# Softplus summed by TensorE alone, one scan input moved to PSUM, and other places in the queues of a Macaron-Mamba kernel

### What is the reference?

```python
dt = softplus(dt_raw @ dt_proj_w.T + dt_proj_b)      # (l, 256)
dA = exp(einsum('bld,dn->bldn', dt, -exp(A_log)))    # 16 states n for each of 256 channels
dBx = (dt * x)[..., None] * B[:, :, None, :]
h = dA_t * h + dBx_t                                 # scan over the 256 tokens
y = einsum('bdn,bn->bd', h, C_t)
...
x = x + 0.5 * ffn(layernorm(x))                      # silu(gate) * up, then down; FP4 blocks
x = x + attn(layernorm(x))                           # conv, silu, the scan above, gate z, out_proj
x = x + 0.5 * ffn(layernorm(x))
```

### What was edited?

State (1,1) leaves the SBUF buffers for the two PSUM banks, which then hold twelve states of a sequence, and its exponential goes between those of (4,0) and (3,1). 1 + e goes to SBUF (sp_one) and TensorE adds five terms, -(1+e), 1 (a product of a row of ones with a row of ones), e, ln(1+e) and relu, ahead of the third piece of hidden's transposes. On ScalarE sp_one and sp_ln come ahead of dA (5,1), the third piece and dt's copy change places with dA (6,1). On VectorE the sums of yo and x1 come behind scan (6,1), and the statistics of f come ahead of scan (7,0). On GpSimd the second hidden scaling comes ahead of the hC of the sequence before, and p's norm behind an hC.

```diff
@@ -40,7 +40,7 @@
     NC = NS // CN
     GC = 2
     NG = NC // GC
-    AHEAD_STATES = [(1, 1), (2, 0), (2, 1), (3, 0), (4, 0)]
+    AHEAD_STATES = [(2, 0), (2, 1), (3, 0), (4, 0)]
     BANK_STATES = [(c, j) for c in range(NC) for j in range(CN) if (c, j) not in AHEAD_STATES]
     RING = 4
     AHEAD = 5
@@ -53,7 +53,7 @@
 
     DOWN = 1.0 + 2.0 ** -22
     CHUNKS = NSEQ * NC
-    ZEROS = 1 + CN + len(AHEAD_STATES)
+    ZEROS = 2 + CN + len(AHEAD_STATES)
     LN_EXP = "natural_log_exp_and_others"
 
     ctx = ExitStack()
@@ -129,7 +129,8 @@
         p_shift = sb("p_shift", [P, TS])
         p_n = sb("p_n", [P, TS, DM])
         nT = sb("nT", [P, TAPS - 1 + L])
-        sp_abs, sp_exp, sp_ln, sp_relu, sp_lost = (sb(f"sp_{n}", [P, NH, L]) for n in ("abs", "exp", "ln", "relu", "lost"))
+        sp_abs, sp_exp, sp_ln, sp_relu, sp_one = (sb(f"sp_{n}", [P, NH, L]) for n in ("abs", "exp", "ln", "relu", "one"))
+        ones = sb("ones", [1, HL])
         xc = [sb(f"xc{k}", [P, NH, L]) for k in range(2)]
         zs = [sb(f"zs{k}", [P, TS, DI]) for k in range(RING)]
         bc = [sb(f"bc{k}", [2 * NS, L]) for k in range(2)]
@@ -162,7 +163,7 @@
         x_trans x_evac gu_ps g_evac u_evac h_ready h_amax h_scd h_inv h_sc h_norm h_mag h_t h_round h_quant
         h_trans h_evac down_ps f_res
         p_bn p_stats p_var p_rstd p_neg p_shift p_norm n_trans n_evac z_ps conv_ps xc_ok zs_ok bc_ps bc_ok bc_out
-        dt_ps sp_abs sp_relu sp_exp sp_one sp_ln sp_lost dt_sum dt_ok dtx_ok
+        dt_ps sp_abs sp_relu sp_exp sp_one sp_ln dt_sum dt_ok dtx_ok
         BC_in0 BC_in1 BC_in2 BC_in3 dA_ok dA_early dBx_ok scan_ok hC_ok y_acc y3_ok y3_trans y3_evac o_ps x2_ok
         """.split()
         S = {n: sem(n + "_sem") for n in names}
@@ -331,6 +332,7 @@
             for t, v in ((minus_half, -0.5), (minus_one, -1.0), (eps, EPS)):
                 nc.gpsimd.memset(t[:], v).then_inc(S["half_ok"], 1)
             nc.gpsimd.memset(nT[:, 0:TAPS - 1], 0.0).then_inc(S["zeros"], 1)
+            nc.gpsimd.memset(ones[:], 1.0).then_inc(S["zeros"], 1)
             pool.wait_ge(S["half_ok"], 3)
 
             def layer_norm(mv, rs, sh, a, b, name, n):
@@ -361,16 +363,14 @@
             def iteration(k):
                 i = k.i
                 for c in range(NC):
-                    if c == 7 and k.norm:
-                        layer_norm(p_mv, p_rstd, p_shift, 0, TS, "p", norms(i))
+                    if c == 0 and k.end:
+                        a, b = k.end
+                        by_block(h_xn[:, a:b], h_q[:, a:b], h_sc[:, a:b], (b - a) * HB, "h_round", feeds(i - 3), "h_quant")
                     if c == 6 and k.head:
                         a, b = k.head
                         by_block(x_xn[:, a:b], x_q[:, a:b], x_sc[:, a:b], (b - a) * XB, "x_round", feeds(i - 1), "x_quant")
                     if k.has_chunk(c - 1):
                         hC_chunk(k, c - 1)
-                    if c == 0 and k.end:
-                        a, b = k.end
-                        by_block(h_xn[:, a:b], h_q[:, a:b], h_sc[:, a:b], (b - a) * HB, "h_round", feeds(i - 3), "h_quant")
                     if c == 1 and k.head:
                         a, b = k.head
                         wait_past(pool, "x_trans", feeds(i - 2))
@@ -379,6 +379,8 @@
                         a, b = k.body
                         wait_past(pool, "h_trans", feeds(i - 3) * NF)
                         by_block(h_xn[:, a:b], h[:, a:b], h_inv[:, a:b], (b - a) * HB, "h_inv", feeds(i - 2), "h_norm")
+                    if c == 7 and k.norm:
+                        layer_norm(p_mv, p_rstd, p_shift, 0, TS, "p", norms(i))
                     if c == 7 and k.start:
                         layer_norm(f_mv, f_rstd, f_shift, *k.start, "f", feeds(i))
 
@@ -484,6 +486,7 @@
                 dA(k, 1, 0)
                 dA_ahead(k, 3, 0)
                 dA_ahead(k, 4, 0)
+                dA(k, 1, 1)
                 dA(k, 3, 1)
                 dA(k, 4, 1)
 
@@ -524,23 +527,22 @@
                     last.then_inc(S["sp_relu"], 1)
                     act.wait_ge(S["sp_abs"], pr)
                     nc.scalar.activation(sp_exp[:], sp_abs[:], ACT.Exp, scale=-1.0).then_inc(S["sp_exp"], 1)
-                dA(k, 5, 1)
                 if k.prep:
-
                     act.wait_ge(S["sp_exp"], pr)
                     act.wait_ge(S["sp_relu"], pr)
-                    nc.scalar.activation(a_ps[:], sp_exp[:], ACT.Identity, bias=1.0).then_inc(S["sp_one"], 1)
+                    nc.scalar.activation(sp_one[:], sp_exp[:], ACT.Identity, bias=1.0).then_inc(S["sp_one"], 1)
                     nc.scalar.activation(sp_ln[:], sp_exp[:], ACT.Ln, bias=1.0).then_inc(S["sp_ln"], 1)
+                dA(k, 5, 1)
                 if k.end:
-                    for q in range(NF):
-                        hidden_piece(k, q)
-
-
+                    hidden_piece(k, 0)
+                    hidden_piece(k, 1)
                 dA(k, 6, 0)
-                dA(k, 6, 1)
                 if k.prep:
                     act.wait_ge(S["dt_sum"], pr)
                     nc.scalar.copy(dt[1 - par][:], a_ps[:]).then_inc(S["dt_ok"], 1)
+                if k.end:
+                    hidden_piece(k, 2)
+                dA(k, 6, 1)
                 if k.head:
                     act.wait_ge(S["x_trans"], feeds(i - 1))
                     nc.scalar.copy(xqT[:, ha * P:hb * P], u_ps[:, ha * P:hb * P]).then_inc(S["x_evac"], 1)
@@ -551,7 +553,6 @@
                 if k.norm:
                     normalize(p_n, x1[(n + 2) % RING], p_rstd, p_shift, 0, TS, "p", norms(i))
                 dA(k, NC, 0)
-                dA_ahead(k, NC + 1, 1)
                 dA_ahead(k, NC + 2, 0)
                 if k.norm:
                     act.wait_ge(S["n_trans"], norms(i))
@@ -721,11 +722,6 @@
                 dBx_chunk(k, 6)
                 if k.head:
                     add_big(x_xn[:, a:b], x_m[:, a:b], x_q[:, a:b], "x", F)
-                if k.prep:
-
-                    dve.wait_ge(S["sp_one"], pr)
-                    nc.vector.scalar_tensor_tensor(sp_lost[:], a_ps[:], -1.0, sp_exp[:], ALU.add, ALU.subtract
-                                                   ).then_inc(S["sp_lost"], 1)
                 if k.head:
                     take_big(x_m[:, a:b], x_q[:, a:b], "x", F)
                 scan_state(k, 5, 1)
@@ -740,6 +736,7 @@
                     dve.wait_ge(S["o_ps"], tails(i))
                     nc.vector.tensor_tensor(fx[n][:, TS:NT, :], g_ps[:, 0:TS * DM].rearrange("p (t d) -> p t d", d=DM),
                                             x1[(n - 1) % RING][:], ALU.add).then_inc(S["x2_ok"], 1)
+                scan_state(k, 6, 1)
                 if k.end:
 
                     ea, eb = k.end
@@ -752,7 +749,6 @@
                         last = nc.vector.scalar_tensor_tensor(x1[(n + 2) % RING][:], f_ps[:, 0:TS, :], 0.5,
                                                               fx[(n - 3) % RING][:, 0:TS, :], ALU.mult, ALU.add)
                     last.then_inc(S["f_res"], 1)
-                scan_state(k, 6, 1)
                 if k.norm:
                     dve.wait_ge(S["f_res"], feeds(i - 3))
                     stats(x1[(n + 2) % RING], p_bn, p_mv, 0, TS, "p", norms(i))
@@ -762,17 +758,16 @@
                     wait_past(dve, "dBx_ok", chunks(i, NC - 1))
                     dve.wait_ge(S["dt_ok"], pr)
                     nc.vector.tensor_tensor(dtx_ps[:], a_ps[:], xc[1 - k.par][:], ALU.mult).then_inc(S["dtx_ok"], 1)
-                scan_state(k, 7, 0)
-                dBx_chunk(k, 8)
-                if k.body:
-                    add_big(h_xn[:, ba:bb], h_m[:, ba:bb], h_q[:, ba:bb], "h", BF)
                 if k.start:
                     if sa == 0:
                         dve.wait_ge(S["x_in"], 16 * feeds(i))
                     if k.tail:
                         dve.wait_ge(S["x2_ok"], tails(i))
                     stats(fx[n], f_bn, f_mv, sa, sb, "f", feeds(i))
+                scan_state(k, 7, 0)
+                dBx_chunk(k, 8)
                 if k.body:
+                    add_big(h_xn[:, ba:bb], h_m[:, ba:bb], h_q[:, ba:bb], "h", BF)
                     take_big(h_m[:, ba:bb], h_q[:, ba:bb], "h", BF)
                 scan_state(k, 7, 1)
 
@@ -932,6 +927,16 @@
                             last = nc.tensor.matmul(g_ps[:, t * DM:(t + 1) * DM], y3T[:, hh, t * P:(t + 1) * P],
                                                     opT[:, hh, :], start=(hh == 0), stop=(hh == NH - 1))
                     last.then_inc(S["o_ps"], 1)
+                if k.prep:
+
+                    pe.wait_ge(S["sp_one"], pr)
+                    pe.wait_ge(S["sp_ln"], pr)
+                    nc.tensor.matmul(a_ps[:].rearrange(flat), minus_ident[:], sp_one[:].rearrange(flat), start=True, stop=False)
+                    nc.tensor.matmul(a_ps[:].rearrange(flat), ones[:, 0:P], ones[:], start=False, stop=False)
+                    for term in (sp_exp, sp_ln, sp_relu):
```

(13 more changed lines are left out.)

### What does the profiler show before the change?

How to read it: one execution, slowest core, us unless ns; L and a number is a source line. 1 busy time by engine, 2 the same in 40 slices (tenths; PEclk the granted TensorE clock), 3 DMA queues, 4 the chain that set the end, 5 groups by cost and what they waited for, 6 DMA issues and landing times. The chain is left out here.

```text
span 807.9 us, 9307 instructions
## 1 busy us (share of the span) xinstructions
PE 577.5 (71%) x2903; PEld 441.9 (55%) x2903; DVE 718.8 (89%) x1025; ACT 525.3 (65%) x1158; POOL 563.5 (70%) x380
## 2 busy tenths in 40 slices
PE   2657778787776768587787677785887858666555
PEld 1344556565554647465565556574756647555443
DVE  6342989999999999999999999999999998999742
ACT  3454867677776676867767766768677666764442
POOL 3341769686868777777868687777787786877532
PEclk9868888889898979899898979798989889887675
DMA  3004241524141413332332414233333224430000
GB/s 82 0 7 142 77 163 55 162 75 143 60 157 52 161 63 107 116 107 105 92 94 76 148 53 150 74 107 110 107 104 114 65 80 131 151 101 18 7 13 13
DMA packets 30093, 73.54 MB, mean 91 GB/s; under 512 B 3324, under 2 KB 13661, under 8 KB 30045
## 3 DMA queue, kind: packets, MB, share of 16 engines
q1 hardware_dynamic: 29056, 72.53, 28.0%
q10 hardware_dynamic: 988, 0.43, 0.2%
HBM read 70.33 MB, written 2.62 MB: 90 GB/s over the span
## 5 line engine op out<-in xcount | busy, mean ns | idle before, releaser
L358 POOL TENSOR_TENSOR hC<-hs,BC 128x1024 f32<-128x1024 f32 x128 | 359.8, 2811 | 30.5 <-DVE hs L670 29.2
L670 DVE TENSOR_TENSOR_SCAN hs<-dA_ps,dBx 128x512 f32<-128x512 f32 x176 | 211.2, 1207 | 5.8 <-ACT dA_ps L440 5.6
L440 ACT ACTIVATE dA_ps<-dt,negA 128x255 f32<-128x255 f32 x352 | 151.9, 467 | 56.7 <-DVE hs L670 56.4
L833 PE MATMUL y_ps<-ident,hC 128*128 128x128 f32 x1024 | 144.6, 288 | 17.0 <-POOL hC L358 16.7
L650 DVE TENSOR_TENSOR dBx<-BC,dtx_ps 128x1024 f32<-128x1024 f32 x128 | 152.7, 1193 | 0.0
L833 PEld LDWEIGHTS y_ps<-ident,hC 128*128 128x128 f32 x1024 | 125.8, 150 | 31.7 <-POOL hC L358 22.4
L670 DVE TENSOR_TENSOR_SCAN hs<-dA_sb,dBx 128x512 f32<-128x512 f32 x80 | 110.0, 1407 | 0.0
L847 PE MATMUL f_ps<-wguT,xqT 128*128 128x352 f32 x64 | 35.7, 649 | 63.0 <-ACT xc L497 63.0
L350 POOL TENSOR_TENSOR x_xn<-x_q,x_sc 128x256 f32<-128x256 f32 (+1 forms) x22 | 18.1, 821 | 84.3 <-DVE x_q L591 82.5
L854 PE MATMUL f_ps<-ident,h_xn 128*128 128x128 f32 (+1 forms) x128 | 24.4, 301 | 65.6 <-ACT hqT L475 51.4
L875 PE MATMUL a_ps<-nT,inT 128*128 128x256 f32 x256 | 70.5, 437 | 0.0
(11 more groups left out here) (144 smaller groups left out, 1193.8 us busy)
## 6 DMA issues: line engine op xcount, KB each, us to landing
BC<-bc_rows SPq DMA_DIRECT2D x64, 1024.0 KB, 6.1
fx<-in_L_attn_x_dram SPq DMA_DIRECT2D x16, 128.0 KB, 2.1
out_dram<-yo SPq DMA_DIRECT2D x16, 128.0 KB, 1.9
bc_rows<-bc SPq DMA_DIRECT2D x16, 32.0 KB, 1.5
in_raw<-in_L_attn_in_proj_w_dram ACTq DMA_DIRECT2D x1, 256.0 KB
sg<-in_L_ffn_w_down_dram SPq DMA_DIRECT2D x1, 176.0 KB, 3.2
sg<-in_L_ffn_w_gate_dram SPq DMA_DIRECT2D x2, 64.0 KB, 3.4
op_raw<-n_L_attn_out_proj_w_dram ACTq DMA_DIRECT2D x1, 128.0 KB
```

The costliest lines, as they stand in the source:

```text
L358: nc.gpsimd.tensor_tensor(hC[b][:], hs[b][:], C.unsqueeze(2).to_broadcast([P, CN, NH, L]), ALU.mult).then_inc(S["hC_ok"], 1)
L440: last = nc.scalar.activation(dst[:, hh, 1:L], dt[p][:, hh, 1:L], ACT.Exp, scale=negA[:, hh, s:s + 1])
L670: nc.vector.tensor_tensor_scan(hs[s][:, j].rearrange(flat), dA.rearrange(flat), dBx[c % 2][:, j].rearrange(flat), 0.0, ALU.mult, ALU.add). ...
L833: last = nc.tensor.matmul(y_ps[:, t, hh * P:(hh + 1) * P], hC[c % RING][:, j, hh, t * P:(t + 1) * P], ident[:], is_transpose=True, start=F ...
```

### What were the times without the change?

| | before |
|---|---|
| span of the profiled execution (its own time) | 807.9 us (809.93 us) |
| VectorE (DVE) busy | 718.8 us, 89% |
| ScalarE (ACT) busy | 525.3 us, 65% |
| GpSimd (POOL) busy | 563.5 us, 70% |
| TensorE (PE) busy | 577.5 us, 71% |
| mean granted TensorE clock | 0.852 |
| scans from dA_ps, 200 to 600 us: mean, idle of VectorE before them | 1207 ns, 2.2 us |
| scans from dA_sb, 200 to 600 us: mean | 1433 ns |
| h_inv (TENSOR_SCALAR), 88 elements a partition: mean | 180 ns |
| TensorE, from the third hidden transposes (403.24 us) to the end of the transposes of x (412.26 us) | 9.0 us, of it 2.7 us for the three terms of softplus |

### What happened to the run time?

Slower: a run takes 5.2% more time than it did.

With the change the kernel takes 851.85 us (median, 851.14 to 852.12), before 809.8 us measured beside it: ratio 1.0518, 95% interval 1.0497 to 1.0538, so 42 us slower, 2.6 us for each of the 16 sequences.

The account below looks back on a forecast made before the run. VectorE was taken to set the pace, 44.6 us a sequence. Its 36 us of gains would end as waits, as the longer chain adds 2.0 us a sequence, 32 us in all: 840 us, range 790 to 862.

Parts of the forecast that it names:

- The wait: On ScalarE, the exponential of (4,1) waits for scan (1,1); silu, gate and up, dt projection, softplus move 2.5 us back.
- The mis-sized term: On TensorE, the sum of five terms ahead of the transposes of x: 0.86 us each, 4.3 us.
- f's statistics: On VectorE, moved ahead of scan (7,0), they give back 1.2 us a sequence.
- hand-overs: Allowance added to the net 1.5 us of the longer chain: 0.5 us a sequence.
- The gain: On VectorE, work and stalls removed (sp_lost, x_inv, scan of (1,1) from PSUM): 2.3 us a sequence, 36 us over 16.
- The part that concerns x_inv: On VectorE, x_inv stands behind GpSimd's hC; with hC about 1.5 us earlier, up to 1.4 us a sequence comes back.
- The place of the wait: At scan (7,0) on VectorE: its exponential would end at 416.4 us, where the scan now starts at 413.7.

Follow-up runs that it names:

- The new places alone: Kernel before with only the changed kernel's places on GpSimd and VectorE (hidden scaling, p's norm, yo, x1, f's statistics): 786.11 us, ratio 0.9676.

### Why was the prediction right, and where it was off?

I forecast a slower kernel, 840 us between 790 and 862, and it is 851.85 us. The main cause of the loss is that state (1,1) went from an SBUF buffer to the two PSUM banks. That part alone, made in the kernel before, took 852.75 us; the changed kernel with that part taken back took 802.8 us, 7 us faster than before.

The wait. I argued that the exponential of (4,1), queued ahead of the silu table load, would have to wait for scan (1,1) and push silu, gate and up, dt and softplus 2.5 us back. The trace shows the wait (1.34 us) and, measured from x_am (VectorE's reduction to the block maxima of f_n, just ahead of these exponentials), a table load 2.2 us later. With (4,1) in a buffer of its own, so that it waits for no scan, the load came 1.4 us earlier and the time was 827.8 us, 24 us less. The rest of the state's 49 us lies in the exponential of (1,1) that now also stands ahead of the load (0.83 us later than with (1,1) in SBUF) and in gate and up, which with a slower TensorE took 9.9 us from load to load, against 8.5 us with (1,1) in SBUF. The kernel before was no faster there (9.7 us): the new places alone bring this stretch to 8.7 us, and the state's move takes that gain away. I had no term for it, and why it happens stays open.

The mis-sized term. I put the sum of five terms at 4.3 us, 0.86 us a term, the pace that three had before. It took 4.9 us in four of eight sequences, and 6.6 us in the other four, where the clock fell in the middle of the sum (granted 0.75 over it, from 1.00 a few microseconds earlier). I worked out 1.0 us more from sp_ln to the end of x's transposes; measured, the stretch grew by 2.7 us in the mean, mostly from 9.58 us to 11.37 or 13.06 us. Three of the five terms left out gave back 36.6 us in the kernel with (1,1) in SBUF, which shows what the sum's length is worth on this path.

That the total still came within 12 us of my number is in part luck. Up to the transposes of x I had the chain 2.6 us a sequence longer, and it was 4.2 us longer. Behind them I had 0.7 us back (1.2 us for f's statistics, less 0.5 us for hand-overs), and it was 1.8 us. So I put 1.6 us too little on the chain and took 1.1 us too little off behind it, and these two misses cancel for the most part.

Each of the two costs was dearer with the other: the state cost 36 us with the old softplus and 49 us with the new, the new softplus 17 us with the state in SBUF and 30 us with it in a bank. My sum only added them, and no run shows where the extra 13 us arise.

The gain. I counted 2.3 us a sequence on VectorE, 36 us. The part that concerns x_inv was right in mechanism and size: 1558 to 176 ns once GpSimd's hC ran earlier. The Trainium skill (SBUF — State Buffer, section "SBUF: two separate sides") describes the ports that GpSimd shares with some kinds of VectorE instructions as a lock held for a whole instruction, where the later one blocks; by that rule x_inv stands until hC ends, and the trace before agrees: hC runs from 427.47 to 429.82 us, x_inv from 427.99 to 429.86 us. I missed that the first pass of h_q would shed 0.75 us too, which is part of what came back behind the transposes. The new places alone made the kernel 23.6 us faster, so that gain was real, and in the changed kernel it turned into waits.

The place of the wait. I looked for it at scan (7,0). It stands at (5,1), with 1.59 us, and above all at (6,1), with 3.29 us, and (7,0) waits 0.23 us. The reason is ScalarE's new order: the exponential of (5,1) is queued behind 1+e and ln(1+e), and that of (6,1) behind dt's copy, which waits for the five terms, and behind the third hidden piece. The chain is the one I summed, and scans met it earlier than I wrote. The 7.1 us of waits for f_ps (between 200 and 600 us) are on it too, as that product stands behind the sum on TensorE.

### What carries over to other kernels?

A buffer given up is paid where its pool is emptied: look at what stands in the queue behind the instruction that now waits for a turn, here a table load with gate and up, the dt projection and softplus behind it. Work taken off a busy engine is a gain only while the chain through the other engines is shorter than what is left; add up that chain, once at each clock level that its stretch has shown. Moves, a buffer and a new sum went together here, and the moves alone were the better kernel.

### What did the runs show of the hardware that I had not expected?

TensorE's granted clock fell inside a run of matmuls with no gap: in the kernel after, 1.00 at 418.0 to 421.2 us, a wait of 1.69 us for sp_ln, then 0.75 as a mean over the five terms: 1.00 over the first 2.1 us and 0.59 over the last 4.0. The spacing of the terms went from 1.02 to 1.70 us. In the same kernel the sum that starts at 283.08 us had a wait of 1.68 us ahead of it, ran at 1.00 throughout and took 4.9 us. The wait alone therefore doesn't decide it, and what does stays open.

The idle time ahead of gate and up went with a slower clock as well: in one sequence of the changed kernel they ran at 0.50 for at least 3.7 us after 6.22 us of waiting, which is the 1.2 GHz level; with (1,1) back in SBUF at 1.00 after 1.98 us. Between 200 and 600 us the first pair of matmuls took 1.51 us in all nine starts of the changed kernel (waits of 5.35 to 6.43 us), in eight of nine of the kernel before, and in three of nine with (1,1) in SBUF, where it took 0.83 us in the other six. There a wait of 2.92 us was followed by the slow pair and one of 4.21 us by the fast one, so the length of the wait alone doesn't decide here either. The Trainium skill (TensorE: Matmul & The Clock Gate, Part 1) knows two levels, 1.2 and 2.4 GHz, with the lower one for an idle array; the 0.50 and 1.00 here agree, and the 0.75 lies between them as a mean over a stretch that has both.
